# Scores of attention 0 from stacked fp16 halves, all FFN biases on ScalarE, and the third maximum subtraction one place earlier

## The chip, the cores and the metric

The kernel runs on the 8 cores of one Trainium2 chip, one batch element on each core, all with the same program. The metric is the device time of the slowest core in microseconds. A profiled execution gives, for each core, the span from its first to its last instruction.

## What is computed

Each core takes `x` (128 tokens x 128) and a context (120 x 128) through four blocks, each added to the stream:

```
x = x + attention0(ctx, ctx, layernorm(x))      # 16 heads of width 8, one 8x8 Wq, Wk, Wv for all heads
x = x + moe(layernorm(x))                       # 16 routed experts, the top 4 taken, 2 shared
x = x + attention1(layernorm(x), ctx, mask)     # one head of width 128
x = x + fff(layernorm(x))                       # three tree-routed FFNs q, k, v, then attention over tokens
```

The change touches two of them. In attention 0 the scores of head h are `q_h k_h^T / sqrt(128)`, with `q = layernorm(x) Wq^T` and `k = ctx Wk^T` in pieces of 8 columns, then a softmax over the 120 context rows. In the last block each of the three nets computes

```
hidden = relu(x @ w1 + b1) * one_hot(leaf)      # 16 leaves of width 64, 1024 columns for each net
out    = hidden @ w2 + one_hot(leaf) @ b2
```

and then `softmax(q k^T / sqrt(128)) v`.

## The kernel before, in words

The program is written by hand, one instruction list for each engine, with semaphores between them; nothing is scheduled by a planner. An engine works its list in order, so a wait holds up all that stands behind it.

**Attention 0.** SyncE and ScalarE load `ctxT_sb` and `xw` (x and the two 8x8 weights). TensorE first runs filler products of a zero tile (`warm`, L537). Then one product folds the two small weights (L546), VectorE masks it to the heads' diagonal blocks (`wqk`, L403), TensorE transposes the centred x and the spread rstd (L551, L554), one product gives the queries (L557), and VectorE scales them (`qT0`, L408). ScalarE has meanwhile made `keys_by` (L305): the context with all but one head of a group masked to zero. Heads are numbered by `p` (0 to 3) and `j` (0 to 3). `scores(p)` (L563) is one fp32 product on the rows 32p to 32p+31 of the array, 480 columns wide, with four heads in it; the four `p` stand one behind the other. `scoresT_of(p, j)` (L568) makes the transposed scores, 16 fp32 products, with `p` changing fastest. VectorE takes the row maximum of each `SC[p]` (`negative_max`, L388), TensorE subtracts it in the transposed scores by four more small products (`less_max(p)`, L575), and ScalarE takes the exponential (L313). `denominators(p)` and `values(p)` (both L582) are the products with the exponentials. VectorE's reciprocal and `onT` follow, and L639 ends the attention. Each fp32 product is two passes of the array in the trace, a transpose or a 16-bit product one.

The order on TensorE behind the scores is: less_max 0, `WOC` (L619), less_max 1, denominators 0, less_max 2, denominators 1, less_max 3, values 0 and 1, denominators 2 and 3, values 2 and 3.

**The last FFN.** The 24 chunks of 128 hidden columns are worked in six groups of four (net q has groups 0 and 1, k has 2 and 3, v has 4 and 5). Groups 0 and 1 are multiplied with the stream before its normalization and scaled by VectorE (`scale_raw`, L496). `BY_DVE = (0, 3, 5)` says which groups VectorE takes: it adds the bias (L507), then does the relu and the mask by leaf (L511). `BY_ACT = (2, 1, 4)` are the groups where ScalarE does bias and relu (L355, four instructions for each group) and GpSimd the mask (L296). TensorE runs `ffn_up` of groups 2 to 5 (L735), then `ffn_down` of groups 0, 1, 2, 3 and half of 4 (L750). The scores of the last attention (L776) stand there, behind a wait for `qT` (ScalarE, L363) and `kT` (VectorE, L520), which read the finished nets q and k; then come the remaining chunks and the end.

Of the kernel before, what the change touches and what calls it, by code (L numbers as in the profile page):

```python
# [13 lines left out]
F16 = mybir.dt.float16  # L14
BF16 = mybir.dt.bfloat16
U8 = mybir.dt.uint8
ALU = mybir.AluOpType
# [6 lines left out]
S2 = 120  # L24
# [9 lines left out]
BY_DVE = (0, 3, 5)  # L34
BY_ACT = (2, 1, 4)
# [8 lines left out]
X_WK, X_WQ, X_KQ, X_END = D, D + HD, D + 2 * HD, D + 2 * HD + GROUPS  # L44
# [12 lines left out]
def build(nc: bass.Bass, x, ctxT, packv, packc, tree, up0, down0, w1, w2, leafb, out):  # L57
    stack = ExitStack()
    with stack:
        def sb(name, shape, dt=F32):  # L60
            return stack.enter_context(nc.sbuf_tensor(name, shape, dt))

        def sem(name):
# [26 lines left out]
        wqt, wqk = sb("wqt", [128, HEADS, HD]), sb("wqk", [D, D])  # L90
        x0T, rb0, qT0 = sb("x0T", [D, T]), sb("rb0", [128, T]), sb("qT0", [128, T])
        keys_by = sb("keys_by", [128, GROUPS, S2])
# [54 lines left out]
        s_fold, s_wqk, s_keys = sem("folded"), sem("wqk_ready"), sem("keys_by_head")  # L147
        s_ln0, s_r0, s_x0c, s_x0Tp, s_x0T, s_rb0p, s_rb0, s_qp, s_qT0 = (
            sem("ln0_step"), sem("rstd0"), sem("x_centred"), sem("x_centredT_psum"), sem("x_centredT"), sem("rstd0_spread"),
            sem("rstd0_taken"), sem("queries_psum"), sem("queries"))  # L150
        s_wqt, s_center, s_wocp, s_woc, s_cvop, s_cvoc, s_x0b = (
            sem("query_weights_tiled"), sem("centring_matrix"), sem("wo_centred_psum"), sem("wo_centred"), sem("cvo_psum"),
# [25 lines left out]
        s_fup, s_ba, s_bv, s_hp, s_hv, s_net, s_q, s_k, s_v = (  # L178
            sem("ffn_up"), sem("biased_act"), sem("biased_dve"), sem("hidden_pool"), sem("hidden_dve"), sem("net_out"), sem("q_taken"), sem("k_taken"), sem("v_taken"))
# [5 lines left out]
        FOLD, X0T_P, RB0, QT0_P = bank[0], bank[1], bank[2], bank[3]  # L185
# [32 lines left out]
        def _(pool):  # L218
# [40 lines left out]
            pool.wait_ge(s_ln0, 2)  # L259
# [34 lines left out]
            for i, g in enumerate(BY_ACT):  # L294
                pool.wait_ge(s_ba, i + 1)
                pool.tensor_tensor(hid[:, 4 * g:4 * g + 4, :], biased[:, 4 * g:4 * g + 4, :], taken_of(g), ALU.mult).then_inc(s_hp, 1)  # L296

        @block.scalar
        def _(act):
            act.dma_start(xw[:, :], x).then_inc(s_x, 16)  # L300
            act.wait_ge(s_x, 16)
            act.activation(wqt[:, :, :], xw[:, None, X_WQ:X_WQ + HD].broadcast_to([128, HEADS, HD]), ACT.Copy).then_inc(s_wqt, 1)
# [55 lines left out]

            for g in BY_ACT:
                bias_relu(g)  # L360
# [9 lines left out]
        def _(dve):  # L370
# [15 lines left out]
            def negative_max(p):  # L386
# [10 lines left out]
            dve.wait_ge(s_ln0, 2)  # L397

            dve.tensor_scalar(x0b[:, 0:D], x_sb[:, :], mv[:, 0:1], None, ALU.subtract).then_inc(s_x0c, 1)
            dve.tensor_scalar(ve0[:, :], mv[:, 1:2], EPS, None, ALU.add).then_inc(s_ln0, 1)  # L400
            dve.wait_ge(s_same, 3)
            dve.wait_ge(s_fold, 1)
            dve.tensor_tensor(wqk[:, :].rearrange("d (p j e) -> d j p e", p=PER, e=HD),  # L403
                              FOLD[:, 0:D].rearrange("d (j p e) -> d j p e", p=PER, e=HD),
                              same_head[:, :, :].rearrange("d (j p) e -> d j p e", p=PER), ALU.mult).then_inc(s_wqk, 1)
            dve.wait_ge(s_qp, 1)
            dve.wait_ge(s_rb0, 1)
            dve.tensor_tensor(qT0[:, :], QT0_P[:, 0:T], rb0[:, :], ALU.mult).then_inc(s_qT0, 1)  # L408
# [14 lines left out]
            dve.wait_ge(s_x0b, 1)  # L423
# [81 lines left out]
            def hidden(g, src):  # L505

                dve.tensor_tensor(biased[:, 4 * g:4 * g + 4, :], src, pc[:, C_B1 + 4 * g:C_B1 + 4 * g + 4, None].broadcast_to([128, 4, T]),  # L507
                                  ALU.add).then_inc(s_bv, 1)
                dve.wait_ge(s_bv, BY_DVE.index(g) + 1)
                dve.wait_ge(s_taken, 1)  # L510
                dve.scalar_tensor_tensor(hid[:, 4 * g:4 * g + 4, :], biased[:, 4 * g:4 * g + 4, :], 0.0, taken_of(g), ALU.max, ALU.mult  # L511
                                         ).then_inc(s_hv, 1)
# [20 lines left out]
        def _(pe):  # L533
            def warm(count, where=bank[7], width=512):

                for _ in range(count):
# [4 lines left out]
            warm(5)  # L541
            warm(1, width=256)

            pe.wait_ge(s_x, 16)
            pe.wait_ge(s_wqt, 1)
            pe.matmul(FOLD[:, 0:D], wqt[:, :, :].rearrange("k h e -> k (h e)"),  # L546
                      xw[:, None, X_WK:X_WK + HD].broadcast_to([128, HEADS, HD]), start=True, stop=True).then_inc(s_fold, 1)
            warm(1, width=128)
            pe.wait_ge(s_id, 2)
            pe.wait_ge(s_x0c, 1)  # L550
            pe.transpose(X0T_P[:, 0:T], x0b[:, 0:D], ident[:, :]).then_inc(s_x0Tp, 1)  # L551
            warm(1, width=256)
            pe.wait_ge(s_r0, 1)
            pe.transpose(RB0[:, 0:T], rstd[:, 0:1].broadcast_to([T, 128]), ident[:, :]).then_inc(s_rb0p, 1)  # L554
            pe.wait_ge(s_wqk, 1)
            pe.wait_ge(s_x0T, 1)
            pe.matmul(QT0_P[:, 0:T], wqk[:, :], x0T[:, :], start=True, stop=True).then_inc(s_qp, 1)  # L557
            warm(1, width=384)
            pe.wait_ge(s_qT0, 1)
            pe.wait_ge(s_keys, GROUPS)  # L560
# [6 lines left out]
            def scoresT_of(p, j):  # L567
                pe.matmul(SCT[p][0:S2, j * T:(j + 1) * T], keys_by[32 * p:32 * p + 32, j, :], qT0[32 * p:32 * p + 32, :],  # L568
                          start=(j == 0), stop=False, tile_position=(32 * p, 0), skip_group_check=True)
# [40 lines left out]
            for p in range(PER):  # L610
                scores(p)
            for j in range(GROUPS):
                for p in range(PER):
                    scoresT_of(p, j)
            pe.wait_ge(s_idh, 2)
# [107 lines left out]
            def read(g):  # L723

                if g < RAW:
                    pe.wait_ge(s_scaled, g + 1)
                else:
                    pe.wait_ge(*((s_ba, BY_ACT.index(g) + 1) if g in BY_ACT else (s_bv, BY_DVE.index(g) + 1)))

            def ffn_up(g):  # L730
                if g >= 4:
                    read(g - 4)
# [19 lines left out]
            def ffn_down(g, i0=0, i1=4):  # L752
                net = 4 * g // CH
                pe.wait_ge(*((s_hp, BY_ACT.index(g) + 1) if g in BY_ACT else (s_hv, BY_DVE.index(g) + 1)))
# [16 lines left out]
            for g in range(4):  # L771
                ffn_down(g)
# [34 lines left out]
def _layout(a):  # L807
# [19 lines left out]
    row = np.arange(128)  # L827
    by_tile = row.reshape(GROUPS, PER, HD).transpose(1, 0, 2).reshape(128)
    for col, m in ((C_AQ, f["L1_xattn_Wq"].T), (C_AK, f["L1_xattn_Wk"][by_tile]), (C_AV, f["L1_xattn_Wv"][by_tile]), (C_AO, f["L1_xattn_Wo"]),
# [13 lines left out]
    for b in range(CORES):  # L843
# [5 lines left out]
        ctxT[:, 0:S2] = f["ctx_1024"][b].T[by_tile]  # L849
# [4 lines left out]
        xw[:, X_KQ:X_KQ + GROUPS] = row[:, None] % (GROUPS * HD) // HD == np.arange(GROUPS)  # L854
# [24 lines left out]
```

## Time and profile before

| | |
|---|---|
| median of 3 runs | 47.44 us (47.44 to 47.59) |
| the profiled execution | 47.43 us |
| its slowest core (core 3), span | 45.4 us |
| spans of the 8 cores | 44.0, 45.3, 43.2, 45.4, 43.9, 43.6, 43.0, 44.1 us |
| core 3: TensorE busy | 39.0 us (86%) |
| core 3: VectorE, ScalarE, GpSimd busy | 24.3, 18.0, 16.4 us |

Some 2.0 us of the execution's time lie outside the slowest core's span. Line numbers are those of the kernel before. Times in rows are microseconds from the start of the core's span. Where a row says `x8`, it merges eight instructions, and its second number reaches from the start of the first to the end of the last. PE is TensorE, PEld its weight loads, DVE VectorE, ACT ScalarE, POOL GpSimd.

### The profile page before, as it was taken

The page shows a single profiled execution, that of the slowest core. Times are in us where ns is not written, and L with a number is a line of the kernel's source. Part 1 is how long each engine was busy: PE and PEld are TensorE (multiplying, and loading weights), DVE is VectorE, ACT ScalarE, POOL GpSimd, SP SyncE. Part 2 cuts the span into 40 slices and gives each one's busy share as a digit, 9 for nine tenths or more (in the row PEclk, how much of TensorE's full clock was granted, in tenths as well). Part 3 has the DMA queues.
Part 4 walks back from the last instruction along what each step waited for, and adds up shares of the span by engine and source line. Part 5 has one row for each costly group of instructions (what it writes and reads, how often), then busy time and mean ns, then how long its engine had stood idle before and what let it go on. Part 6 is the DMA issues. An engine that isn't in the chain of part 4 may idle for free.

```text
span 45.4 us, 903 instructions; the slowest of 8 cores (43.0 to 45.4 us)
## 1 busy us (share of the span) xinstructions
PE 39.0 (86%) x327; PEld 29.3 (65%) x327; DVE 24.3 (54%) x65; ACT 18.0 (40%) x51; POOL 16.4 (36%) x44
## 2 busy tenths in 40 slices
PE   1999999997999988999999699999992699999400
PEld 1226642976678756999924199788990699987200
DVE  0025120799807346729755565376999998221320
ACT  0949400008560744999942520007696002015000
POOL 4995182000195039892531003500569920000000
PEclk9999999999999999999999999999999999999995
DMA  0222998799999998998300000000000000000001
GB/s 0 64 60 57 198 248 202 157 319 299 307 373 313 314 339 249 325 346 303 130 11 0 0 14 0 7 0 0 0 0 0 0 0 0 0 0 0 0 0 57
DMA packets 1503, 5.33 MB, mean 117 GB/s; under 512 B 175, under 2 KB 860, under 8 KB 1244
## 3 DMA queue, kind: packets, MB, share of 16 engines
q1 hardware_dynamic: 1356, 5.21, 38.6%
q10 hardware_dynamic: 144, 0.08, 0.6%
q8 instruction: 2, 0.03, 0.3%
q14 instruction: 1, 0.01, 0.1%
HBM read 5.22 MB, written 0.07 MB: 116 GB/s over the span
## 4 chain that ended last, share of the span: by engine, by line
PE 72%; DVE 13%; issue 5%; ACT 3%; DVEq 0%
PE bank L750 12%; PE bank L537 8%; PE bank L582 5%; PE bank L661 5%; PE bank L676 5%; PE bank L563 4%; PE bank L710 4%; PE bank L568 4%; DVE biased L507 4%; DVE hid L511 3%; PE bank L575 3%; PE bank L735 2%; PE bank L546 2%; PE bank L557 1%; ACT probT L313 1%
## 5 line engine op out<-in xcount | busy, mean ns | idle before, releaser
L537 PE MATMUL bank<-zero 128*128 128x512 f16 (+3 forms) x18 | 6.4, 458 | 1.0 <-DVE zero L392 1.0
L296 POOL TENSOR_TENSOR hid<-biased,taken 128x512 f32<-128x512 f32 x3 | 3.9, 1307 | 3.6 <-ACT biased L355 3.6
L750 PE MATMUL bank<-hid,w_sb 128*128 128x128 f32 x32 | 3.8, 278 | 1.3 <-DVE hid L511 1.3
L750 PEld LDWEIGHTS bank<-hid,w_sb 128*128 128x128 f32 x32 | 3.6, 192 | 1.5 <-DVE hid L511 1.5
L313 ACT ACTIVATE probT<-bank 120x512 f32<-120x512 f32 x4 | 2.3, 597 | 5.5 <-PE bank L575 5.4
L222 POOL TENSOR_TENSOR rstd<-ve,minushalf 128x1 f32<-128x1 f32 x3 | 1.7, 568 | 7.5 <-DVE ve L376 7.5
L735 PE MATMUL bank<-x3nT,w_sb 128*128 128x128 f32 x32 | 4.3, 283 | 0.0
L735 PEld LDWEIGHTS bank<-x3nT,w_sb 128*128 128x128 f32 x32 | 3.8, 191 | 0.3 <-issue 0.2
L355 ACT ACTIVATE biased<-bank,pc 128x128 f32<-128x128 f32 x8 | 2.3, 362 | 3.9 <-PE bank L735 3.9
L537 PEld LDWEIGHTS bank<-zero 128*128 128x128 f16 x18 | 2.2, 127 | 2.4 <-issue 1.1
L388 DVE TENSOR_REDUCE negmax<-bank 128x4 bf16<-128x480 f32 x4 | 2.4, 649 | 2.1 <-PE bank L563 2.1
L511 DVE SCALAR_TENSOR_TENSOR hid<-biased,taken 128x512 f32<-128x512 f32 x3 | 3.2, 1059 | 0.1
L661 PE MATMUL bank<-x1nT,up_sb 128*128 128x128 f32 x18 | 2.4, 279 | 0.2 <-DVE x1nT L384 0.2
L568 PEld LDWEIGHTS bank<-qT,keys_by 32*120 32x120 f32 x32 | 2.0, 319 | 0.9 <-issue 0.9
L661 PEld LDWEIGHTS bank<-x1nT,up_sb 128*128 128x128 f32 x18 | 2.2, 191 | 0.4 <-issue 0.4
L266 POOL TENSOR_TENSOR downc<-down_sb,downc 128x768 f32<-128x768 f32 (+1 forms) x2 | 2.3, 1158 | 0.1
L750 PE MATMUL bank<-w_sb,hid 128*128 128x128 f32 x16 | 2.3, 275 | 0.0
L710 PE MATMUL bank<-x3cT,w_sb 128*128 128x128 f32 x16 | 2.2, 281 | 0.0
L263 POOL TENSOR_SCALAR downc<-dsum 128x9 f32<-128x9 f32 x1 | 0.3, 279 | 5.2 <-DVE dsum L415 5.2
L710 PEld LDWEIGHTS bank<-x3cT,w_sb 128*128 128x128 f32 x16 | 2.0, 194 | 0.1
L676 PE MATMUL bank<-downc,gated 128*128 128x129 f32 x16 | 2.0, 280 | 0.0
L563 PE MATMUL bank<-keys_by,qT 32*128 32x480 f32 x8 | 2.0, 1083 | 0.1
(185 smaller groups left out, 80.1 us busy)
## 6 DMA issues: line engine op xcount, KB each, us to landing
w_sb<-in_w SPq DMA_DIRECT2D x2, 1536.0 KB, 14.6
down_sb<-in_down SPq DMA_DIRECT2D x1, 576.0 KB, 6.1
up_sb<-in_up SPq DMA_DIRECT2D x1, 576.0 KB, 9.5
pc<-in_packc SPq DMA_DIRECT2D x1, 318.0 KB, 7.1
pv<-in_packv SPq DMA_DIRECT2D x1, 192.0 KB, 2.7
leafb_sb<-in_leafb SPq DMA_DIRECT2D x1, 192.0 KB, 9.5
xw<-in_x ACTq DMA_DIRECT2D x1, 74.0 KB, 2.3
ctxT_sb<-in_ctxT SPq DMA_DIRECT2D x1, 64.0 KB, 2.1
```

The source lines that it names most:

```text
L296: pool.tensor_tensor(hid[:, 4 * g:4 * g + 4, :], biased[:, 4 * g:4 * g + 4, :], taken_of(g), ALU.mult).then_inc(s_hp, 1)
L313: act.activation(probT[:, p, :], SCT[p][0:S2, :], ACT.Exp, scale=SCALE).then_inc(s_p, 1)
L388: dve.tensor_reduce(negmax[:, p, :], SC[p][:, 0:GROUPS * S2].rearrange("t (j k) -> t j k", k=S2), AX.X, ALU.max, negate=True).then_inc(s_n ...
L511: dve.scalar_tensor_tensor(hid[:, 4 * g:4 * g + 4, :], biased[:, 4 * g:4 * g + 4, :], 0.0, taken_of(g), ALU.max, ALU.mult).then_inc(s_hv, 1)
L537: pe.matmul(where[:, 0:width], zero[:, :].broadcast_to([128, 128]), zero[:, :].broadcast_to([128, width]), start=True, stop=True)
L563: pe.matmul(SC[p][:, 0:GROUPS * S2], qT0[32 * p:32 * p + 32, :], keys_by[32 * p:32 * p + 32, :, :].rearrange("d j k -> d (j k)"), start=Tr ...
L568: pe.matmul(SCT[p][0:S2, j * T:(j + 1) * T], keys_by[32 * p:32 * p + 32, j, :], qT0[32 * p:32 * p + 32, :], start=(j == 0), stop=False, ti ...
L661: last = pe.matmul(UP[i][:, (c - c0) * T:(c - c0 + 1) * T], up0_sb[:, c * 128:(c + 1) * 128], src[:, :], start=True, stop=True)
L676: return pe.matmul(Y1[:, 0:DM], src[:, c, :], downc[:, c, :], start=first, stop=last)
L710: done = pe.matmul(FUP[c // 4][:, c % 4 * T:(c % 4 + 1) * T], w1_sb[:, c * 128:(c + 1) * 128], xcT[3][:, :], start=True, stop=True)
L735: last = pe.matmul(FUP[g % 4][:, i * T:(i + 1) * T], w1_sb[:, c * 128:(c + 1) * 128], xnT[3][:, :], start=True, stop=True)
L750: return pe.matmul(FACC[net][:, 0:128], *((w, act) if net < 2 else (act, w)), start=start, stop=stop)
```

## The change

**Attention 0.** Queries are no longer formed. The folded 8x8 product is transposed against before, masked, and multiplied onto the context, so that the keys carry both weights and the query side is just the normalized x. Both sides are split into a high and a low fp16 half. They are stacked so that a head has 32 rows: x as (high, high, low, low), the keys as (high, low, high, low), 8 rows each. A product over these 32 rows in fp16 gives all four partial products. Each side is transposed by four fp16 transposes (L561 and L566 of the changed kernel), and copied out of PSUM by VectorE and ScalarE. The scores are now 16 fp16 products of 120 columns, the transposed ones 16 of 128 columns, four on the same rows of the array one behind the other. The copy of the centred x into `x0b` moves to GpSimd. The filler products are all 512 columns wide.

**Subtraction.** less_max 2 stands ahead of denominators 0, less_max 3 ahead of denominators 1, and denominators 2 between values 0 and values 1.

**FFN.** ScalarE does bias and relu for all six groups, in the order 2, 0, 1, 3, 4, 5. The mask of groups 2 and 3 is GpSimd's, that of 0, 1, 4 and 5 VectorE's, one instruction each. `ffn_down` goes through the groups in the order 2, 0, 1, 3.

```diff
-BY_DVE = (0, 3, 5)
-BY_ACT = (2, 1, 4)
+BIASED = (2, 0, 1, 3, 4, 5)
+BY_POOL = (2, 3)
+BY_DVE = (0, 1, 4, 5)
...
-            act.wait_ge(s_ct, 16)
-            for j in range(GROUPS):
-                act.activation(keys_by[:, j, :], ctxT_sb[:, 0:S2], ACT.Copy, scale=xw[:, X_KQ + j:X_KQ + j + 1]).then_inc(s_keys, 1)
-            act.wait_ge(s_x0Tp, 1)
-            act.activation(x0T[:, :], X0T_P[:, 0:T], ACT.Copy).then_inc(s_x0T, 1)
-            act.wait_ge(s_rb0p, 1)
-            act.activation(rb0[:, :], RB0[:, 0:T], ACT.Copy).then_inc(s_rb0, 1)
+            act.wait_ge(s_kk, 1)
+            act.activation(ks4[:, :, 0:3:2, :], FOLD[0:S2, D:2 * D].rearrange("k (g e) -> k g e", e=HD)[:, :, None, :].broadcast_to(
+                [S2, HEADS, 2, HD]), ACT.Copy).then_inc(s_kh, 1)
+            act.wait_ge(s_kTp, 1)
+            act.activation(kst[:, 0:2, :].rearrange("p j k -> p (j k)"), KST_P[0][:, :].bitcast(F16)[:, 0:2 * S2], ACT.Copy
+                           ).then_inc(s_kst, 1)
...
+            dve.wait_ge(s_r0, 1)
+            dve.wait_ge(s_x0c, 1)
+            dve.tensor_scalar(xs4[:, :, 0:2, :], x0c[:, :, :, :], rstd[:, 0:1], None, ALU.mult).then_inc(s_xh, 1)
+            dve.wait_ge(s_xh, 1)
+            dve.scalar_tensor_tensor(xs4[:, :, 2:4, :], x0c[:, :, :, :], rstd[:, 0:1], xs4[:, :, 0:2, :], ALU.mult, ALU.subtract
+                                     ).then_inc(s_xs, 1)
+
+            dve.wait_ge(s_kh, 1)
+            dve.tensor_tensor(ks4[:, :, 1:4:2, :], twice(FOLD[0:S2, D:2 * D]), ks4[:, :, 0:3:2, :], ALU.subtract).then_inc(s_kl, 1)
+            dve.wait_ge(s_xTp, 1)
+            dve.tensor_copy(xst[:, :, :].rearrange("p j t -> p (j t)"), XST_P[:, :].bitcast(F16)[:, 0:GROUPS * T]).then_inc(s_xst, 1)
+            dve.wait_ge(s_kTp, 2)
+            dve.tensor_copy(kst[:, 2:4, :].rearrange("p j k -> p (j k)"), KST_P[1][:, :].bitcast(F16)[:, 0:2 * S2]).then_inc(s_kst, 1)
...
             def scores(p):
-                pe.matmul(SC[p][:, 0:GROUPS * S2], qT0[32 * p:32 * p + 32, :],
-                          keys_by[32 * p:32 * p + 32, :, :].rearrange("d j k -> d (j k)"), start=True, stop=True,
-                          tile_position=(32 * p, 0)).then_inc(s_sc, 1)
+                for j in range(GROUPS):
+                    last = pe.matmul(SC[p][:, j * S2:(j + 1) * S2], queries(p, j), keys(p, j), start=True, stop=True,
+                                     tile_position=(32 * p, 0))
+                last.then_inc(s_sc, 1)
...
             less_max(1)
+            less_max(2)
             denominators(0)
-            less_max(2)
+            less_max(3)
             denominators(1)
-            less_max(3)
             values(0)
+            denominators(2)
             values(1)
-            denominators(2)
             denominators(3)
...
-            for g in BY_ACT:
+            for g in BIASED:
                 bias_relu(g)
...
-            dve.wait_ge(s_scaled, 1)
-            hidden(0, scaled[:, 0:4, :])
-            for g in BY_DVE[1:]:
-                dve.wait_ge(s_fup, g - RAW + 1)
-                hidden(g, FUP[g % 4][:, :].rearrange("p (c t) -> p c t", t=T))
+            dve.wait_ge(s_taken, 1)
+            for g in BY_DVE:
+                dve.wait_ge(s_ba, BIASED.index(g) + 1)
+                dve.tensor_tensor(hid[:, 4 * g:4 * g + 4, :], biased[:, 4 * g:4 * g + 4, :], taken_of(g), ALU.mult).then_inc(s_hv, 1)
...
-            for g in range(4):
+            for g in BIASED[0:4]:
                 ffn_down(g)
```

On TensorE, the program from the folded weights to the first denominators stands like this before (`zero` is the filler, `wqt`/`xw` the folding, `x0T`/`wqk` the queries):

```order
L557 MATMUL bank<-x0T,wqk 128x128
L537 MATMUL bank<-zero 128x384
L563 MATMUL bank<-keys_by,qT 128x480 x4
L568 MATMUL bank<-qT,keys_by 120x128 x16
L575 MATMUL bank<-identh,negmax 120x128 x4
L619 MATMUL bank<-center,pv 128x129
L575 MATMUL bank<-identh,negmax 120x128 x4
L582 MATMUL bank<-probT,ones 32x128 x4
L575 MATMUL bank<-identh,negmax 120x128 x4
L582 MATMUL bank<-probT,ones 32x128 x4
L575 MATMUL bank<-identh,negmax 120x128 x4
```

and like this now, in the changed kernel's own line numbers (`xs` and `ks` are the split halves, `xst` and `kst` their transposed stacks):

```order
L566 MATMUL bank<-identh,ks 128x120 x4
L542 MATMUL bank<-zero 128x512
L582 MATMUL bank<-kst,xst 128x120 x8
L588 MATMUL bank<-xst,kst 120x128 x4
L582 MATMUL bank<-kst,xst 128x120 x4
L588 MATMUL bank<-xst,kst 120x128 x4
L582 MATMUL bank<-kst,xst 128x120 x4
L588 MATMUL bank<-xst,kst 120x128 x8
L595 MATMUL bank<-identh,negmax 120x128 x4
L641 MATMUL bank<-center,pv 128x129
L595 MATMUL bank<-identh,negmax 120x128 x8
L602 MATMUL bank<-probT,ones 32x128 x4
```

The 20 fp32 score products have become 32 fp16 ones, normal and transposed in turns, and eight subtraction products now stand together ahead of the first denominators.

On VectorE, the stretch from the start to the row maxima was this:

```order
L399 TENSOR_SCALAR x0b<-xw,mv 128x128
L400 TENSOR_SCALAR ve<-mv 128x1
L403 TENSOR_TENSOR wqk<-bank,same_head 128x4x4x8
L408 TENSOR_TENSOR qT<-bank,rb 128x128
L388 TENSOR_REDUCE negmax<-bank 128x4 x4
```

and is this now:

```order
L401 TENSOR_SCALAR ve<-mv 128x1
L406 TENSOR_SCALAR x0c<-xw,mv 128x256
L409 TENSOR_TENSOR wqk<-bank,same_head 128x128
L413 TENSOR_SCALAR xs<-x0c,rstd 128x16x16
L415 SCALAR_TENSOR_TENSOR xs<-x0c,rstd,xs 128x16x16
L419 TENSOR_TENSOR ks<-bank,ks 120x32x8
L421 COPY xst<-bank 128x512
L423 COPY kst<-bank 128x240
L391 TENSOR_REDUCE negmax<-bank 128x4 x4
```

Five wide instructions took the place of one between `wqk` and the maxima.

In the last FFN, VectorE's list from the second `scaled` to `kT` was this:

```order
L496 TENSOR_TENSOR scaled<-bank,rb 128x512
L507 TENSOR_TENSOR biased<-scaled,pc 128x512
L511 SCALAR_TENSOR_TENSOR hid<-biased,taken 128x512
L507 TENSOR_TENSOR biased<-bank,pc 128x512
L511 SCALAR_TENSOR_TENSOR hid<-biased,taken 128x512
L507 TENSOR_TENSOR biased<-bank,pc 128x512
L511 SCALAR_TENSOR_TENSOR hid<-biased,taken 128x512
L520 COPY kT<-bank 128x128
```

and VectorE's and ScalarE's lists are now these:

```order
L511 TENSOR_TENSOR scaled<-bank,rb 128x512
L523 TENSOR_TENSOR hid<-biased,taken 128x512 x4
L525 COPY kT<-bank 128x128
L358 ACTIVATE biased<-bank,pc 128x128 x4
L358 ACTIVATE biased<-scaled,pc 128x128 x8
L358 ACTIVATE biased<-bank,pc 128x128 x12
L366 ACTIVATE qT<-bank 128x128
```

VectorE has four wide instructions there instead of six, and ScalarE 24 bias instructions instead of 12 ahead of `qT`.

## Rows read from the trace of the kernel before

**Rows 1.** Chain of waits of core 3: start, length, engine and line
```profile
0.98 2.53 PE bank L537 x6
...
6.24 1.98 PE bank L563 x8
8.23 1.71 PE bank L568 x32
...
10.43 0.61 ACT probT L313
...
15.34 0.46 PE bank L639 x2
...
22.70 0.43 PE bank L537 x2
...
34.01 1.56 DVE hid L511
...
35.61 4.29 PE bank L750 x36
...
39.92 0.46 PE bank L776 x2
```

**Rows 2.** Timeline of core 3, steps ahead of the scores: start, length
```profile
3.84 0.15 DVE L400 TENSOR_SCALAR ve<-mv 128x1 f32<-128x1 f32 x1
...
4.43 0.29 DVE L403 TENSOR_TENSOR wqk<-bank,same_head 128x128 f32<-128x128 f32 x1 [0.44 <-PE bank L546]
...
5.09 0.77 PE L557 MATMUL bank<-x0T,wqk 128*128 128x128 f32 x2
```

**Rows 3.** Groups by line and shape, core 3: busy us, mean ns
```profile
L451 DVE TENSOR_TENSOR gated<-gelu,bank 128x256 f32<-128x256 f32 x4 | 1.4, 415 | 1.1 <-ACT gelu L332 1.1
...
L496 DVE TENSOR_TENSOR scaled<-bank,rb 128x512 f32<-128x512 f32 x2 | 1.4, 676 | 0.0
...
L332 ACT ACTIVATE gelu<-bank 128x256 f32<-128x256 f32 x4 | 1.3, 364 | 0.0
```

**Rows 4.** Timeline of core 0, TensorE: transposed scores, first subtraction
```profile
7.62 1.04 PE L568 MATMUL bank<-qT,keys_by 32*120 32x128 f32 x32
8.62 0.40 PE L575 MATMUL bank<-identh,negmax 128*120 128x128 f16 x4
```

**Rows 5.** Timeline of core 6, TensorE: the same products
```profile
6.58 1.05 PE L568 MATMUL bank<-qT,keys_by 32*120 32x128 f32 x32
```

**Rows 6.** Timeline of core 3, TensorE: third subtraction, all rows of the array
```profile
11.53 0.43 PE L575 MATMUL bank<-identh,negmax 128*120 128x128 f16 x4
```

**Rows 7.** The subtraction's products and weight loads, core 3: min/median/max ns
```profile
L575 PEld LDWEIGHTS bank<-identh,negmax x16: 128/133/224, 9.9 to 12.4; 128*120 128x120 bf16 x16
L575 PE MATMUL bank<-identh,negmax x16: 219/219/362, 9.9 to 12.5; 128*120 128x128 f16 x16
```

**Rows 8.** Timeline of core 3: row maxima and exponentials
```profile
8.25 2.35 DVE L388 TENSOR_REDUCE negmax<-bank 128x4 bf16<-128x480 f32 x4 [2.06 <-PE bank L563]
...
10.43 1.10 ACT L313 ACTIVATE probT<-bank 120x512 f32<-120x512 f32 x2 [4.88 <-PE bank L575]
...
12.00 1.32 ACT L313 ACTIVATE probT<-bank 120x512 f32<-120x512 f32 x2 [0.47 <-PE bank L575]
```

**Rows 9.** Timeline of core 3: the last FFN
```profile
30.98 1.14 ACT L355 ACTIVATE biased<-bank,pc 128x128 f32<-128x128 f32 x4 [3.87 <-PE bank L735]
...
32.27 1.16 POOL L296 TENSOR_TENSOR hid<-biased,taken 128x512 f32<-128x512 f32 x1 [3.22 <-ACT biased L355]
32.30 2.00 PE L735 MATMUL bank<-x3nT,w_sb 128*128 128x128 f32 x16
32.38 1.59 DVE L507 TENSOR_TENSOR biased<-scaled,pc 128x512 f32<-128x512 f32 x1
32.49 1.28 ACT L355 ACTIVATE biased<-scaled,pc 128x128 f32<-128x128 f32 x4 [0.38 <-DVE scaled L496]
33.68 1.11 ACT L355 ACTIVATE biased<-bank,pc 128x128 f32<-128x128 f32 x4
...
37.76 0.69 DVE L511 SCALAR_TENSOR_TENSOR hid<-biased,taken 128x512 f32<-128x512 f32 x1
39.49 0.29 DVE L520 COPY kT<-bank 128x128 f32<-128x128 f32 x1 [1.04 <-PE bank L750]
```

**Rows 10.** The page's DMA line: 40 slices of the span, tenths busy
```profile
DMA  0222998799999998998300000000000000000001
```

More of the change, by code:

```diff
@@ L89, in build @@
         rstd = sb("rstd", [T, 4])
-        wqt, wqk = sb("wqt", [128, HEADS, HD]), sb("wqk", [D, D])
-        x0T, rb0, qT0 = sb("x0T", [D, T]), sb("rb0", [128, T]), sb("qT0", [128, T])
-        keys_by = sb("keys_by", [128, GROUPS, S2])
+        x0c = sb("x0c", [T, HEADS, 2, HD])
+        xs4, ks4 = sb("xs4", [T, HEADS, 4, HD], F16), sb("ks4", [S2, HEADS, 4, HD], F16)
+        wkt, wqk = sb("wkt", [128, HEADS, HD]), sb("wqk", [D, D])
+        xst, kst = sb("xst", [128, GROUPS, T], F16), sb("kst", [128, GROUPS, S2], F16)
         negmax = sb("negmax", [T, PER, GROUPS], BF16)
@@ L182, in build @@
             sem("self_out"), sem("x3_full"), sem("out_ready"))
-        FOLD, X0T_P, RB0, QT0_P = bank[0], bank[1], bank[2], bank[3]
+        FOLD, KST_P, XST_P = bank[0], (bank[1], bank[0]), bank[2]
         SC, SCT = bank[4:8], bank[0:4]
@@ L293, in _ @@
             pool.wait_ge(s_taken, 1)
-            for i, g in enumerate(BY_ACT):
-                pool.wait_ge(s_ba, i + 1)
+            for g in BY_POOL:
+                pool.wait_ge(s_ba, BIASED.index(g) + 1)
                 pool.tensor_tensor(hid[:, 4 * g:4 * g + 4, :], biased[:, 4 * g:4 * g + 4, :], taken_of(g), ALU.mult).then_inc(s_hp, 1)
@@ L540, in _ @@
             pe.wait_ge(s_zero, 1)
-            warm(5)
-            warm(1, width=256)
+            warm(6)
             pe.wait_ge(s_x, 16)
[L545 to L551, printed above, removed]
@@ new lines, in _ @@
+            warm(1)
+            pe.wait_ge(s_ct, 16)
+            pe.wait_ge(s_wqk, 1)
+            pe.matmul(FOLD[0:S2, D:2 * D], ctxT_sb[:, 0:S2], wqk[:, :], start=True, stop=True).then_inc(s_kk, 1)
+            warm(1)
+            pe.wait_ge(s_xs, 1)
+            pe.wait_ge(s_idh, 2)
+            for j in range(GROUPS):
+                last = pe.transpose(XST_P[:, :].bitcast(F16)[:, j * T:(j + 1) * T], xs4[:, PER * j:PER * j + PER, :, :].rearrange("t g c e -> t (g c e)"), identh[:, :])
+            last.then_inc(s_xTp, 1)
@@ new lines, in _, with keys @@
+            warm(1)
+            pe.wait_ge(s_kl, 1)
+            for j in range(GROUPS):
+                last = pe.transpose(KST_P[j // 2][:, :].bitcast(F16)[:, j % 2 * S2:(j % 2 + 1) * S2], ks4[:, PER * j:PER * j + PER, :, :].rearrange("k g c e -> k (g c e)"),
+                                    identh[0:S2, 0:S2])
+                if j % 2:
+                    last.then_inc(s_kTp, 1)
+            warm(1)
+            pe.wait_ge(s_xst, 1)
+            pe.wait_ge(s_kst, 2)
+            def keys(p, j):
+                return kst[32 * p:32 * p + 32, j, :]
@@ new lines, in queries, with scoresT @@
+            def queries(p, j):
+                return xst[32 * p:32 * p + 32, j, :]
+            def scores(p):
+                for j in range(GROUPS):
+                    last = pe.matmul(SC[p][:, j * S2:(j + 1) * S2], queries(p, j), keys(p, j), start=True, stop=True,
+                                     tile_position=(32 * p, 0))
+                last.then_inc(s_sc, 1)
+            def scoresT(p):
+                for j in range(GROUPS):
+                    pe.matmul(SCT[p][0:S2, j * T:(j + 1) * T], keys(p, j), queries(p, j), start=(j == 0), stop=False,
+                              tile_position=(32 * p, 0), skip_group_check=True)
@@ L608, in values @@
                     last.then_inc(s_pv, 1)
[L610 to L615, printed above, removed]
+            scores(0)
+            scores(1)
+            scoresT(0)
+            scores(2)
+            scoresT(1)
+            scores(3)
+            scoresT(2)
+            scoresT(3)
             less_max(0)
@@ L826, in _layout @@
     packc, tree = _constants()
-    row = np.arange(128)
-    by_tile = row.reshape(GROUPS, PER, HD).transpose(1, 0, 2).reshape(128)
-    for col, m in ((C_AQ, f["L1_xattn_Wq"].T), (C_AK, f["L1_xattn_Wk"][by_tile]), (C_AV, f["L1_xattn_Wv"][by_tile]), (C_AO, f["L1_xattn_Wo"]),
+    for col, m in ((C_AQ, f["L1_xattn_Wq"].T), (C_AK, f["L1_xattn_Wk"]), (C_AV, f["L1_xattn_Wv"]), (C_AO, f["L1_xattn_Wo"]),
                    (C_BO0, f["L0_xattn_bo"][:, None]), (C_BO1, f["L1_xattn_bo"][:, None]),
```

70 lines of the change are left out of this document (24 added, 46 removed).

## The prediction, as it was put on record

> **What bounds the kernel now.** I read the spans of the cores first, then the slowest core's chain of waits, then the timelines of the two stretches that the change touches. TensorE carries most of the chain. Of the parts that change, four stand out in [rows 1]: the scores and transposed scores, 6.24 to 9.94 us; the way from the first exponential at 10.43 to the end product at 15.34; VectorE's bias and mask of group 0, which ends at 35.57; and, started by it, a row of down products of 4.29 us up to the last scores at 39.92. TensorE has nothing to do between the end of the up products at 34.30 [rows 9] and 35.61.
>
> A second thing is to be seen in the rows of different cores. The 32 passes of the transposed scores take 1.71 us in the chain of core 3 [rows 1], but 1.04 and 1.05 on cores 0 and 6 [rows 4, 5]. The 512-column fillers tell why: at the start of core 3 five of 512 and one of 256 columns take 2.53 us, some 0.43 for 512; at 22.70 two take 0.43, so 0.215 each [rows 1]. These are TensorE's two levels, 1.2 and 2.4 GHz. Core 3 works its scores at the lower one and has the first exponential at 10.43 [rows 1]; core 0 has its first subtraction done at 9.02 [rows 4]. The slowest core is slowest for its late rise, and the metric is that core's.
>
> **Attention 0, up to the scores.** I lay the new list out on core 3 at the low level. The folding and `wqk` stay where they are, so `wqk` is ready at 4.72 [rows 2]. The key product is of the size of L557, 0.77 us from start to result [rows 2]: 5.5. The high half on ScalarE is 256 columns wide like a gelu, 0.36 [rows 3]: 5.9. The low half on VectorE, 256 columns, 0.42 [rows 3]: 6.35. The x side runs beside it on VectorE: ve 0.15, three instructions of 256 columns at 0.42, with `wqk` (0.29) between, end near 5.6, ahead of the wait for the keys, so they cost nothing unless they grow by over 0.3 us. Behind the low half of the keys VectorE copies the 512 columns of `xst`, 0.68 [rows 3], to 7.05. TensorE has a filler and four transposes ahead of that: the key transposes, 4 x 0.107 at the low level, run from 6.5 to 6.95, result at 7.15; VectorE's last copy, 240 columns, 0.40, ends at 7.55. ScalarE's copy is done before. The scores start at 7.6 instead of 6.24. I keep 7.4 to 7.9.
>
> **The scores.** The 32 products stream 16 x 120 and 16 x 128 columns in one pass. Before, four row groups worked at the same time: 128 fp32 columns each 1.71/32 = 0.053 us at the low level. Now four products on the same rows follow each other, so little of that is left. The trace has no such products. The nearest are the subtraction's: 16-bit, 128 columns, each with its own weight load of 120 columns, the same rows (all of them) four times in a row; four take 0.43 with 0.219 for one [rows 6, 7], so a step of (0.43 - 0.219)/3 = 0.070 at the high level. From below the step is bounded by 512 columns in 0.215: 0.054 for 128; from above by a load (0.133) plus that stream, 0.187, if no load is hidden. I take 0.070. From 7.6: 32 x 0.070 = 2.24, 9.84, then the first subtraction, 0.43, and 0.02 to ScalarE: first exponential at 10.29, if the clock is up by 7.6. Before it was 10.43.
>
> The Trainium skill ("TensorE: Matmul & The Clock Gate", Part 3, "What overlaps and what doesn't") says that a weight load overlaps a running product only when their row groups differ. By it the four products on one tile would pay load and stream in turn, which is the third case below; the step of 0.070 in [rows 6], less than one load record, speaks against it in that strict form.
>
> **The clock.** On core 3 only one filler of 384 columns lies between the query product's result at 5.86 [rows 2] and the scores at 6.24 [rows 1], and shorter ones between the steps before. The new list puts a filler of 512 columns (0.43 at the low level) between all steps. By the times above, one gap of some 0.35 us is left before the key product and one of 0.15 after it. So I expect every core to be at 2.4 GHz when the scores start, the late ones too. If a late core stays low until 9.9, it does (9.9 - 7.6)/0.107 = 21 products in that time, the other 11 by 10.67, and the first exponential starts at 11.1.
>
> **The subtraction.** Before, exponentials 3 and 4 waited: they start at 12.00 and about 12.7, since less_max 2 and 3 stand behind denominators, which wait for exponential 1 and 2. The last ends at 13.32, 2.89 after the first began [rows 8]. Two exponentials without a wait take 1.10, against 0.60 for one [rows 8], so a step of 0.50. Four take 3 x 0.50 + 0.60 = 2.10, if the maxima keep up: the first score bank is ready at 8.1, the four maxima take 2.35 [rows 8], to 10.45; less_max 3 then ends at about 11.8, just as exponential 4 wants it. Behind the last exponential the same products stand as before: start of the end product 2.02 later (15.34 - 13.32). So the last exponential ends at 10.29 + 2.10 = 12.39 instead of 13.32: **-0.93**. Its inputs don't hold it: the transfers are far ahead [rows 10], and the reduction of `down0` follows the maxima as before.
>
> The middle of the kernel moves as a block. GpSimd's extra copy is read only behind the end product at 15.34, and costs nothing.
>
> **The FFN.** ScalarE: group 2 from 30.98. A group from PSUM takes 1.14 or 1.11, one from `scaled` 1.28, with the next starting 0.1 before the end (32.49 to 33.68) [rows 9]. So group 0 is done at 33.3, 1 at 34.5, 3 at 35.5, 4 at 36.5, 5 at 37.6. VectorE's mask is 0.69 when GpSimd is idle [rows 9]: 34.0, 35.2, 37.25, 38.3. Beside GpSimd a like instruction took 1.59 or 1.56 [rows 9, 1]; in the new order GpSimd works group 2 until 33.4 and group 3 from 35.55 to 36.7 (1.16), when VectorE has none of its masks to do. TensorE is free at 34.30 with group 2 ready since 33.4. Eight passes take 8 x 4.29/36 = 0.95 [rows 1]: groups 2, 0, 1, 3 end at 35.25, 36.2, 37.15, 38.1, and none waits for its mask. `qT` can be taken once ScalarE is through with its biases, 37.6 + 0.28; net k is readable at 38.3, when VectorE ends its last mask; `kT` 0.29 more, and the last scores start 0.14 later, at 38.7 instead of 39.92: **-1.2**. If each group took 1.28 with no overlap, ScalarE ends at 38.66, `kT` at 39.65 and the last scores start at 39.8, worth only -0.1; if `kT` waited for net k alone, -1.3. Behind the last scores nothing changes.
>
> **Sum.** 47.43 - 0.93 - 1.2 = **45.3 us**. The profiled time is that of the median, 47.44, so the sum stands to both alike. A difference under 0.3% (0.14 us) can't be told from none.
>
> **Rivals.**
> 1. *The clock of the late cores still rises near 9.9.* For it: the change adds gaps of its own around `wqk` and before the scores, and fillers as wide as these did not bring the level up by 3.5 on core 3. Then the last exponential ends at 11.1 + 2.10 = 13.2, worth -0.12: 46.1 us. With a rise at 10.5 it is about 46.3.
> 2. *The FFN gives nothing back,* since ScalarE's 24 instructions, not VectorE, hold `qT` and the last mask. Against it: 1.11 to 1.14 in two of three groups. Time 47.43 - 0.93 - 0.1 = 46.4 us.
> 3. *Slower: same-row products don't hide their weight loads.* Step 0.187, 32 x 0.187 = 6.0, first exponential at 14.05 and last at 16.15, +2.8, less 1.2: 49.0 us. It decides from a step of 0.137 on: 7.6 + 32 x 0.137 + 0.45 + 2.10 = 14.5 is the 1.2 above 13.32 that the FFN gives back. Against it: [rows 6].
> 4. *A split copy is far slower than I took it* (16-byte pieces, fp16 out of PSUM). Each 0.1 us on the path to the scores costs 0.1; with all five on the path longer by 0.2 it is 46.3 us.
>
> **Chances.** Forecast 0.60 (own range 44.6 to 45.8), rival 1: 0.18, rival 2: 0.06, rival 3: 0.05, rival 4: 0.08, none of these 0.03. The low end is a step of 0.054, worth 0.5 more, or 44.8; with a start of the scores at 7.4 it is 44.6. The high end takes in rivals 1, 2 and 4: 46.5. Only rival 3 and half of the last 0.03 lie on the slow side, and a mix of 1, 2 and 4 (-0.1, -0.1, +1.0) could reach it too: faster 0.90, same 0.03, slower 0.07.
>
> **What would show it.** Scores start near 7.6 on late cores; a step near 0.07 in them; transposed scores of equal length on all cores; four exponentials in 2.1 us without a gap; down products starting right at the end of the up products, without idle time; last scores 1.2 us earlier relative to the first bias. The forecast is wrong if the slowest core's score products come at 0.107 or more, or if TensorE waits for a mask inside the down products.

## The result and the profile after

The changed kernel takes **44.31 us** (median of 4 executions, 44.22 to 44.49) against 47.44 before; the ratio is 0.935, with a 95% interval of 0.931 to 0.939. The forecast was 45.3 us with a range of 44.6 to 46.5, so the kernel gained 3.13 us where 2.1 were forecast, and the time lies below the range. Medians here and below are of all executions of a kernel, and ratios leave out executions more than 1.5% above the fastest of their kernel.

All eight cores are now within 0.5 us of each other. These are their spans and mean granted clocks in the profiled execution:

```profile
core 0: 42.3 us, clock 1.000
core 1: 42.0 us, clock 1.000
core 2: 42.3 us, clock 1.000
core 3: 42.3 us, clock 1.000
core 4: 42.1 us, clock 1.000
core 5: 41.8 us, clock 0.994
core 6: 41.8 us, clock 1.000
core 7: 41.9 us, clock 1.000
```

Before, they lay between 43.0 and 45.4 us. The printed mean clock does not show the two levels: it was 0.987 for core 3 before, though that core ran a fifth of its span, from 0.98 to about 9.9 us, at 1.2 GHz. The lengths of the products do show them.

The chain of waits of core 3 answers [rows 1] (start, length, engine and line of the changed kernel):

```profile
0.98 2.74 PE bank L542 x6
...
7.42 0.38 PE bank L582 x8
7.80 0.02 issue
7.83 1.80 DVE negmax L391 x3
9.62 0.04 issue
9.67 0.43 PE bank L595 x4
10.10 0.36 PE bank L602 x8
10.46 0.36 PE bank L595 x4
10.82 1.67 PE bank L602 x56
...
13.59 0.46 PE bank L661 x2
...
29.22 6.55 ACT biased L358 x24
35.77 0.02 issue
35.79 0.69 DVE hid L523
36.48 0.21 DVE kT L525
...
36.83 0.46 PE bank L791 x2
```

Only the first eight score products are still in the chain: three row maxima of VectorE have taken the place of the rest, and behind them TensorE is in it without a break from 9.67 to 13.57. The end product starts at 13.59 instead of 15.34. In the FFN the chain is now ScalarE's 24 bias instructions, and the last scores start at 36.83 instead of 39.92.

The timeline of core 3 gives the steps (start, length):

```profile
6.43 0.42 DVE L421 COPY xst<-bank 128x512 f16<-128x512 f16 x1
...
7.00 0.28 DVE L423 COPY kst<-bank 128x240 f16<-128x240 f16 x1
...
7.42 0.40 PE L582 MATMUL bank<-kst,xst 32*128 32x120 f16 x8 [0.25 <-DVE kst L423]
...
7.86 0.43 PE L588 MATMUL bank<-xst,kst 32*120 32x128 f16 x9
8.54 0.43 PE L595 MATMUL bank<-identh,negmax 128*120 128x128 f16 x4 [0.24 <-DVE negmax L391]
...
9.01 2.44 ACT L316 ACTIVATE probT<-bank 120x512 f32<-120x512 f32 x4 [1.75 <-PE bank L595]
...
32.27 3.68 PEld L765 LDWEIGHTS bank<-hid,w_sb 128*128 128x128 f32 x32
32.38 3.76 PE L765 MATMUL bank<-hid,w_sb 128*128 128x128 f32 x32
```

The 32 score products run from 7.42 to 8.29, 0.87 us. With 0.21 for one by itself, that is a step of (0.87 - 0.21)/31 = 0.021 us from one start to the next. The first subtraction then waits for VectorE's first row maximum, until 8.54. The four exponentials take 2.44. The down products follow the up products with no idle time.

### The profile page after: what moved, and what is told of

Read it like the earlier page. It is cut to its first block, busy times and chain, and to the rows that moved or that the text cites. A ratio compares the mean times of both kernels' runs of the same rounds, so it can differ in the third digit from the quotient of the medians.

```text
span 42.3 us, 908 instructions; the slowest of 8 cores (41.8 to 42.3 us)
## 1 busy us (share of the span) xinstructions
PE 36.6 (87%) x326; PEld 27.9 (66%) x326; DVE 22.6 (53%) x67; ACT 20.1 (47%) x59; POOL 15.1 (36%) x44
## 4 chain that ended last, share of the span: by engine, by line
PE 60%; ACT 17%; DVE 13%; issue 4%; DVEq 0%
ACT biased L358 15%; PE bank L542 11%; PE bank L683 5%; PE bank L698 5%; PE bank L602 5%; PE bank L732 5%; DVE negmax L391 4%; PE bank L765 3%; PE bank L750 3%; PE bank L595 2%; PE bank L555 2%; DVE hid L523 2%; PE bank L550 1%; PE bank L722 1%; PE bank L799 1%
## 5 line engine op out<-in xcount | busy, mean ns | idle before, releaser
L542 PE MATMUL bank<-zero 128*128 128x512 f16 x19 | 7.4, 486 | 1.0 <-DVE zero L395 1.0
L358 ACT ACTIVATE biased<-bank,pc 128x128 f32<-128x128 f32 x16 | 4.3, 394 | 3.9 <-PE bank L750 3.9
L523 DVE TENSOR_TENSOR hid<-biased,taken 128x512 f32<-128x512 f32 x4 | 2.8, 700 | 3.0 <-ACT biased L358 3.0
L300 POOL TENSOR_TENSOR hid<-biased,taken 128x512 f32<-128x512 f32 x2 | 2.3, 1158 | 5.3 <-ACT biased L358 5.3
L358 ACT ACTIVATE biased<-scaled,pc 128x128 f32<-128x128 f32 x8 | 2.4, 405 | 0.0
L595 PE MATMUL bank<-identh,negmax 128*120 128x128 f16 x16 | 1.7, 231 | 0.4 <-DVE negmax L391 0.2
L765 PEld LDWEIGHTS bank<-w_sb,hid 128*128 128x128 f32 x16 | 2.0, 191 | 0.0
```

The source lines that it names most:

```text
L358: last = act.activation(biased[:, k, :], scaled[:, k, :] if g < RAW else FUP[g % 4][:, k % 4 * T:(k % 4 + 1) * T], ACT.Relu, bias=pc[:, C_ ...
L523: dve.tensor_tensor(hid[:, 4 * g:4 * g + 4, :], biased[:, 4 * g:4 * g + 4, :], taken_of(g), ALU.mult).then_inc(s_hv, 1)
L542: pe.matmul(where[:, 0:width], zero[:, :].broadcast_to([128, 128]), zero[:, :].broadcast_to([128, width]), start=True, stop=True)
L595: last = pe.matmul(SCT[p][0:S2, j * T:(j + 1) * T], negmax[:, p, j:j + 1].broadcast_to([T, S2]), identh[:, :], start=False, stop=True, ski ...
L765: return pe.matmul(FACC[net][:, 0:128], *((w, act) if net < 2 else (act, w)), start=start, stop=stop)
```

## Experiments

A "late core" below is one whose TensorE reaches 2.4 GHz only at the end of the scores or behind them, as core 3 in [rows 1]. In the kernel before, such a core ends above 44.9 us, and no other core does: the spans of its 352 core executions leave a gap between 44.1 and 45.1.

**The parts one by one.** a1 is the kernel before with the FFN part alone, a2 the changed kernel with the old FFN, a3 the kernel before with only this edit, and a4 the changed kernel with it undone:

```diff
             less_max(1)
+            less_max(2)
             denominators(0)
-            less_max(2)
+            less_max(3)
             denominators(1)
-            less_max(3)
             values(0)
+            denominators(2)
             values(1)
-            denominators(2)
             denominators(3)
```

> The FFN part alone. Theory: the parts add, and the last scores come 1.33 us earlier behind the first bias as in the changed kernel, so 47.44 - 1.3 = 46.1 us. Rival: some of it comes only with the new attention (then over 46.4).

> Attention part with its order of subtractions, old FFN. Theory: 47.44 - 1.76 = 45.7 us. Rival, if the parts don't add: over 46.0 or under 45.4.

> The kernel before with the new order of subtractions and denominators only. Theory of the prediction: exponentials 3 and 4 stop waiting, 2.89 us becomes 2.1 to 2.4, so 46.65 to 46.95 us. Rival: the maxima of VectorE (last one at 10.6) hold it, no change, 47.4.

> The changed kernel with the old order. Theory: the third subtraction again waits for the first exponential, last exponential at about 11.85 instead of 11.45: 44.7 us. Rival: the maxima are the bound now, so the order is worth nothing: 44.3.

| | median, us | ratio to before (95% interval) | fastest core over all executions |
|---|---|---|---|
| before | 47.4 | 1 | 43.0 |
| a1, FFN alone | 46.07 | 0.973 (0.968 to 0.979) | 41.7 |
| a2, attention alone | 45.94 | 0.968 (0.963 to 0.974) | 43.0 |
| a3, order alone | 46.82 | 0.987 (0.982 to 0.992) | 42.6 |
| a4, all but the order | 44.92 | 0.945 (0.939 to 0.951) | 42.0 |
| changed | 44.31 | 0.935 (0.931 to 0.939) | 41.8 |

The FFN is worth 1.3 us, as expected, and the order 0.6 in the kernel before. The attention part alone took 45.94, 0.2 more than expected. In the changed kernel the order is worth 0.6 as well, 44.92 against 44.31 (the lowest execution of a4 was 44.62), where 0.4 was expected; that goes against the rival that the maxima alone hold that place. In a3 the exponentials did what the prediction asked of them:

```profile
10.54 2.17 ACT L313 ACTIVATE probT<-bank 120x512 f32<-120x512 f32 x4 [5.04 <-PE bank L575]
```

The last column says more. The attention part with its new order leaves the fastest core at 43.0, where the order alone brings it to 42.6. **On a core whose clock rises early, the fp16 form costs about 0.4 us.** The traces agree: the first exponential starts at 8.03 on core 6 of the kernel before and at 8.42 on core 5 of the changed one, the earliest of each. The wider fillers are not what costs it: with them the kernel before still has its fastest core at 43.0 (d4, below).

```profile
8.03 1.10 ACT L313 ACTIVATE probT<-bank 120x512 f32<-120x512 f32 x2 [2.81 <-PE bank L575]
...
8.42 2.45 ACT L316 ACTIVATE probT<-bank 120x512 f32<-120x512 f32 x4 [1.75 <-PE bank L595]
```

The whole gain of a2 is on the late cores: its slowest core, apart from one at 44.6 in one execution, ended at 43.9, while before it was 45.4. The next question was what removes the late cores.

**Fillers, first round.** b1 is the kernel before with 768 filler columns instead of 384 ahead of the scores; b2 is the changed kernel with its fillers there narrowed (the second edit stands at each of the four fillers behind the opening ones):

```diff
-            warm(6)
+            warm(5)
+            warm(1, width=256)
...
-            warm(1)
+            warm(1, width=128)
```

> The kernel before, with 768 instead of 384 filler columns between the query product and the scores, nothing else. Theory: the late rise of TensorE's clock on the slowest cores is part of the old time, and the missing work ahead of the scores is what delays it; those cores rise before or in the scores, their first exponential moves from 10.43 to about 9.1, 46.1 us. Rival: fillers don't matter, 47.4.

> The changed kernel with its fillers ahead of the scores narrowed from 512 to 128 columns (and the last opening one to 256). Theory: late cores rise only after the scores again, scores and subtraction run at 1.2 GHz there, 44.7 to 45.1 us. Rival: the fp16 form itself keeps the clock up, 44.3.

b1 showed both outcomes: six executions from 47.33 to 48.2 us, each with a core at 45.4 or more, and four from 45.6 to 46.2 with none. Late cores became rarer (12 of 80 core executions), but one of eight is enough for the metric. b2 took **46.49 us**, 2.2 above the changed kernel, where I had expected 0.8 at most. Its slowest core, 7, shows why (timeline, TensorE):

```profile
8.95 0.68 PE L596 MATMUL bank<-identh,negmax 128*120 128x128 f16 x4
...
13.00 0.66 PE L603 MATMUL bank<-probT,ones 120*32 120x128 f32 x8
...
13.85 0.40 PE L603 MATMUL bank<-probT,ones 120*32 120x128 f32 x8
```

Four subtraction products take 0.68 us instead of 0.43: the lower level, and it lasts until 13.8. Cores 2, 3 and 6 of the same run had been at the upper level in their key transposes, and fell back by the first subtraction. This is core 2:

```profile
6.20 0.38 PE L567 MATMUL bank<-identh,ks 120*128 120x120 f16 x4 [0.24 <-DVE ks L419]
...
8.17 0.68 PE L596 MATMUL bank<-identh,negmax 128*120 128x128 f16 x4 [0.24 <-DVE negmax L391]
...
11.37 0.43 PE L603 MATMUL bank<-probT,ones 120*32 120x128 f32 x8
```

So the fp16 form by itself does not keep the clock up: with the narrow fillers even cores that had risen early fell back. The changed kernel's 512-column fillers are worth 2.2 us to it.

**The step of the scores and the fourth subtraction.** b3 puts scores and transposed scores of one p behind each other, eight products on the same rows; b4 moves less_max 3 ahead of denominators 0 as well.

> The changed kernel with scores and transposed scores of one p behind each other, so eight products on the same rows of the array before the rows change. Theory: the step of 0.02 us comes from products on different rows running beside each other across the groups of four; with eight the step grows to 0.04 to 0.06, the 32 products take over 1.2 us, 44.3 to 44.8 us. Rival: 0.02 is the step of a 32-row fp16 product by itself, order without effect: length 0.87 us, 44.3 us.

> The changed kernel with the fourth subtraction also ahead of the first denominators. Theory: the fourth maximum is ready at 10.18, the subtraction stands at 10.46 behind the denominators; it moves up and the last exponential ends 0.15 earlier: 44.15 us. Rival: the reciprocal or the rest of the products holds the end, 44.3 or over.

b3: 44.38 us, no change, with the score products from 7.39 to 8.67 on core 6:

```profile
7.39 0.36 PE L582 MATMUL bank<-kst,xst 32*128 32x120 f16 x4 [0.25 <-DVE kst L423]
7.60 0.22 PE L588 MATMUL bank<-xst,kst 32*120 32x128 f16 x1
7.61 0.22 PE L582 MATMUL bank<-kst,xst 32*128 32x120 f16 x1
7.66 0.21 PE L588 MATMUL bank<-xst,kst 32*120 32x128 f16 x1
7.67 0.21 PE L582 MATMUL bank<-kst,xst 32*128 32x120 f16 x1
```

Two things are read from it. Four products on the same rows with nothing beside them take 0.36 with 0.21 for one, a step of 0.050, which is 120 columns at 2.4 GHz, although each has a load with a record of 0.09: the loads are hidden completely. And from the fifth on, a transposed product on one row group starts every 0.056 us within 0.01 us of a score product on the next: two groups work at once although the program issues them one behind the other. The step is (1.28 - 0.21)/31 = 0.034 there, and 0.021 in the changed kernel's order. In that order fifteen products start on core 3 between 7.63 and 7.86, one in 0.015 us; one row group alone needs 0.050, so three groups or more must be at work (an inference from the starts). That b3 costs no time, where up to 0.5 us was expected to be possible, agrees with the scores being off the chain.

b4: 44.45 us, no gain where 0.15 us was expected. The exponentials shrink to 2.29 us, but the first denominators start at 10.49 instead of 10.03, and from there on TensorE has 64 passes without a break. VectorE's reciprocal starts at 12.08 against 12.12, and the first exponential of this core had started 0.10 earlier, so nothing is gained:

```profile
8.91 2.29 ACT L316 ACTIVATE probT<-bank 120x512 f32<-120x512 f32 x4 [1.75 <-PE bank L595]
...
10.49 0.64 PE L602 MATMUL bank<-probT,ones 120*32 120x128 f32 x16
...
12.08 0.96 DVE L432 RECIPROCAL rden<-bank 128x128 f32<-128x128 f32 x1 [0.54 <-PE bank L602]
```

So TensorE's own work from 9.67 on is the bound of that stretch in the changed kernel, not the last exponential.

**fp32 scores with fillers.** c1 is the kernel before with fillers fitted to its gaps, c2 the same with the new order and the new FFN, d1 is c2 again, d2 the changed kernel again. d4 is the kernel before with 512 columns at every place:

```diff
-            warm(5)
-            warm(1, width=256)
+            warm(6)
...
-            warm(1, width=128)
+            warm(1)
...
-            warm(1, width=256)
+            warm(1)
...
-            warm(1, width=384)
+            warm(1)
+            warm(1)
```

> The kernel before with its fillers ahead of the scores widened to fit every gap without delaying a step on a late core (384, 128 new, 640 columns). Theory: the attention rewrite gains nothing on a core whose clock rises early (43.0 us before and after), all its gain is that no core rises late; so fp32 scores with enough filler should get most of it: no core over 44.3, 46.0 us. Rival: the fp32 form leaves late cores whatever the filler, as the half-filled one did in six of ten runs: 47.4.

> The changed kernel's order of subtractions and FFN with the old fp32 scores and the fillers of c1. Theory: as the changed kernel but for cores that rise inside the scores: 44.3 to 44.8 us. Rival: late cores stay, 45.4 to 45.6 us, and the fp16 form is what removes them.

> The kernel of c2 again: fp32 scores, fitted fillers, new order and FFN. Theory (fillers decide how often, form has a say): early cores at 41.5 us, 0.4 under the changed kernel's, but one core in ten rises after the scores and ends at 43.4 to 43.7, so that a good part of the executions is near 45.5 us. Rival: no late core in 40 or more, median 44.2.

> The changed kernel again. Both: 44.3 us, cores 41.8 to 42.5, no late core but for disturbed ones.

> The kernel before with 512-column fillers at every place ahead of the scores, two of them just ahead, which delays steps on cores at the low level. Theory: fillers as wide as the changed kernel's leave no core late; every core pays up to 0.8 us for the delays: 45.9 to 46.3 us. Rival: late cores stay (then 48).

| | fp16 scores | executions | median, us | cores | cores, fastest to slowest, us | late cores |
|---|---|---|---|---|---|---|
| before | no | 44 | 47.4 | 352 | 43.0 to 46.2 | 85 |
| c1, fitted fillers | no | 4 | 47.44 | 32 | 43.1 to 45.6 | 3 |
| d4, wide fillers | no | 12 | 46.10 | 96 | 43.0 to 44.3 | 0 |
| c2 and d1, fitted, new order, new FFN | no | 11 | 44.23 | 88 | 41.2 to 43.5 | 1 |
| changed and d2, wide fillers | yes | 10 | 44.36 | 80 | 41.8 to 42.5 | 0 |

c1 missed what was expected of it (46.0 us): three of its four executions had a late core. d4 shows what wide fillers do. Nothing but zero products was added to the old kernel, and in 96 core executions none is late: **46.1 us, 1.2 to 1.3 less**, with scores in fp32. The gain is the late cores and nothing else: against the two of 17 executions of the kernel before in the same batch that had no late core (45.62 and 46.08) the ratio is 1.005 (0.998 to 1.011). Over the eight cores of its profiled execution the first exponential starts between 8.29 and 8.87 us, in the changed kernel between 8.42 and 9.01, in the kernel before between 8.03 and 10.43. This is the latest core of d4, core 7:

```profile
8.87 1.10 ACT L313 ACTIVATE probT<-bank 120x512 f32<-120x512 f32 x2 [3.02 <-PE bank L575]
```

With the fitted fillers, the new order and the new FFN, fp32 scores reach 44.2 us, the time of the changed kernel.

Other kernels with widened fillers do have late cores, though few. The core at 43.5 in d1 is one: its transposed scores take 1.93 us, where core 2 of the same execution has them done in 1.05. And a4 and c4, which have the changed kernel's fillers and its fp16 scores, have one each in their profiled executions, at 43.9 and 43.4. These are core 1 of d1 and core 4 of a4; core 4 of c4 has the same 0.59 for its first eight score products, against 0.40 in the changed kernel:

```profile
8.15 1.93 PE L561 MATMUL bank<-qT,keys_by 32*120 32x128 f32 x32
...
4.10 0.77 PE L550 MATMUL bank<-xw,wkt 128*128 128x128 f32 x2 [0.38 <-ACT wkt L306]
...
8.32 0.59 PE L582 MATMUL bank<-kst,xst 32*128 32x120 f16 x8
```

In a4 and c4 the late core's first weight product also starts half a microsecond late, at 4.10 and 4.05 instead of 3.52, after TensorE had waited for ScalarE's copy of the weights. That delay is part of the longer span; whether the wait brings on the late rise is not shown. Over a2, a4, b3, b4, c3 and c4, all with fp16 scores and 512-column fillers, 6 of 26 executions have one or two cores that end 0.8 us or more above the next one; the kernel before had a late core in 41 of 44. So in the changed kernel late cores are rare, and the ten executions of it happened to have none.

**The FFN.** c3 gives VectorE the bias, relu and mask of group 3, c4 puts the down products in the old order 0, 1, 2, 3.

```diff
-BIASED = (2, 0, 1, 3, 4, 5)
-BY_POOL = (2, 3)
-BY_DVE = (0, 1, 4, 5)
+BIASED = (2, 0, 1, 4, 5)
+BY_POOL = (2,)
+BY_DVE = (0, 1, 3, 4, 5)
...
```

> The changed kernel with bias, relu and mask of group 3 on VectorE in its idle 1.36 us. Theory: ScalarE's 6.55 us of biases are what holds the last scores now, and with five groups they end 1.07 earlier, but TensorE's down products then hold it from 36.1 on: 0.1 us gained, 44.2. Rival: VectorE's last mask moves later behind the two new instructions, 44.3 or slower.

> The changed kernel with the down products in the order 0, 1, 2, 3. Theory: group 0's mask ends at 32.31, as TensorE comes free, and group 1's at 33.40, so the order is worth nothing: 44.3. Rival: the last of net q earlier lets the query copy go earlier or net k's later end costs: over 0.3 us either way.

The order of the down products has no effect that shows: two of c4's four executions took 44.24 us, and the other two, 45.38 and 45.53 (median 44.81), are the ones with cores at 43.4 and 43.5, of which the traced one is the late core above. c3 took 44.05, 0.26 less than the changed kernel where 0.1 was expected; `qT` no longer waits for the biases, and the chain is TensorE's down products again.

**Both findings together.** d3 has the fp32 scores of d1 and group 3 on VectorE.

> d1 with group 3's bias on VectorE as well. Theory: 0.1 to 0.2 us under d1 in like executions, 44.1. Rival: as d1.

It took **43.85 us** (43.58 to 44.81), beside 44.19 for d1 and 44.37 for d2 on the same chip: lower than both, by half a microsecond against the changed one and by 0.34 against d1, where 0.1 to 0.2 was expected. Its order and all of its FFN but group 3 are from the change; its scores are the old ones, and its fillers are those fitted to them.

## Why the prediction was right or wrong

- **Direction right, the attention part mis-sized.** On core 3 the FFN gave 1.33 us where 1.2 was put, and the way up to the end product of attention 0 gave 1.75 (15.34 to 13.59) where 0.93 was put. The second carries most of the miss.
- **The scores: the term that was mis-sized.** The step was put at 0.070 us by the nearest row, the subtraction's products; it measured 0.021, and the 32 products took 0.87 instead of 2.24. Two things were missing. On the same rows the step is 0.050, the bare stream (b3), so the weight load adds nothing. And products issued in groups of four on one row group run beside the next group's, which the prediction said was largely lost ("little of that is left"). The scores also started at 7.42 instead of 7.6 (VectorE's last copy took 0.28 where 0.40 was put). Against this stands a wait that the sum had at nothing: the first subtraction waits 0.25 for the first row maximum. So the first exponential came at 9.01 instead of 10.29, earlier by 0.18 + 1.37 - 0.25 - 0.02 = 1.28 us. A smaller step over the 32 products would gain next to nothing more, as that maximum waits only for the first four.
- **The lower bound was wrong for the same reason.** 0.054 was called the bound from below. It holds for one row group at a time; [rows 1] had the evidence against it, 0.053 for 128 fp32 columns at 1.2 GHz with four groups beside each other. No rival lay on the fast side, so the range ended at 44.6.
- **The exponentials: a wait moved in where one went out.** They were to take 2.10; they took 2.44. With the scores this early the third subtraction waits for the third maximum (9.62), and the fourth stands behind the denominators. It gives back 0.34. The way from the last exponential to the end product took 2.14 instead of 2.02, because TensorE's products queue (b4). Together: -1.28 + 0.34 + 0.12 = -0.82 beyond the -0.93 that was put, which makes the -1.75 measured. The waits gave back some of what the step had gained, so the total is nearer to the forecast than the step is.
- **The clock: right in what happens, wrong in what it is worth to the edit.** The forecast that fillers bring up all cores ahead of the scores held on all eight. But the sum gives the first exponential only 0.14 us, from 10.43 to 10.29, with the clock already up, and [rows 4] had the evidence that this is little: core 0, whose clock rose inside its fp32 scores, ended its first subtraction at 9.02. The prediction thus had the new form slower than the old one at the same clock, and it never asked what the fillers alone would give. They give the old kernel 1.2 to 1.3 us (d4), and the fp16 form costs 0.4 on an early core. That the attention part gains at all is the fillers' and the order's doing. Rival 1, a core that stays low, did not come in the changed kernel's ten executions but came in its siblings a4 and c4; in c4 it made 44.24 into 45.38, 1.1 us where 0.8 was put, with the late weights as part of it.
- **The FFN: right, slightly small.** -1.2 was put; the last scores stand 7.61 us behind the first bias instead of 8.94, -1.33. ScalarE's 24 instructions took 6.55 against 6.6 reckoned, and `kT` followed the last mask at once, as forecast. In the first four groups TensorE waited for no mask. The order of the down products, part of the same edit, shows no worth (c4).
- **The weight loads.** The rule of the Trainium skill that the prediction cites, that a weight load overlaps a running product only when their row groups differ ("TensorE: Matmul & The Clock Gate", Part 3, "What overlaps and what doesn't"), does not hold in this trace: the step of 0.050 in b3 is on one row group, and a load record there is 0.09. Another place of the Trainium skill ("TensorE: Matmul & The Clock Gate", Part 2, "Step-by-step: what each phase is for", step 1) has a load pulled ahead also when it goes into a background weight buffer, and with this b3 agrees.

## What to carry to other kernels

Where the metric is the slowest of eight cores, compare cores before engines: a core that runs the same product at half the rate is the bound, and zero products in the gaps ahead of the first heavy stage can be worth all that a rewrite of that stage seems to give. When an edit changes arithmetic and fillers together, try the fillers alone first. And when a term of a sum shrinks, ask at once what becomes late in its place: here the row maxima, then TensorE's own queue.

## What was not expected of the hardware

- A stretch of light 16-bit work with short fillers lets TensorE fall back to 1.2 GHz on cores that had risen: b2's core 2 was at 2.4 GHz at 6.2 us and at 1.2 from 8.2 to about 11.3, though TensorE's longest idle time from 5.3 us on was about 0.4 us.
- Products issued four at a time on one row group overlap the next groups' without any interleaving in the program: 32 products of 120 or 128 columns in 0.87 us.
- VectorE copies 512 fp16 elements a row out of PSUM in 0.42 us, where 512 fp32 ones took 0.68 in an instruction with a second operand [rows 3]. The Trainium skill ("VectorE: DVE Perf Modes", "Why PSUM operands drop a tier") lets a PSUM operand run at double rate in 16 bits and at single rate in fp32, and the trace agrees; the prediction had taken the fp32 row.
